# Group sums and dense results stored through ScalarE's DMA queue, by ScalarE itself, instead of through SyncE's

## The diff under test

ScalarE now issues the store of a group in `evacuate`, behind its copy, and the store of a dense result in `out_of_turn`. It reads the row of the store itself, and waits for the store before and for its own copy. The semaphores `summed_free` and `d_out_free`, by which SyncE told ScalarE that a buffer was free, are gone. SyncE keeps the tile loads, the record loads and the stores of built blocks, in a plain loop. In hop 1 the loads of records now stand ahead of the stores of a block. The end of a hop waits for the last stores.

```diff
             def evacuate(h, i, g, n, s):
                 slot = s % U
-                act.wait_ge(summed_free, i * g + (BEFORE[h] + n + 1))
                 act.wait_ge(group_done, i * g + (BEFORE[h] + n + 1 + U))
                 nc.scalar.copy(summed[:, slot, 0:width[h]], acc[s % 2][0:WIN, 0:width[h]]).then_inc(evacuated, 1)
+                start = act.value_load(base_i[0:1, bass.ds(i * g + (FIRST[h] + n), 1)], min_val=0, max_val=N - 1)
+                act.wait_ge(stored, i * (16 * g) + 16 * (BEFORE[h] + n + 1))
+                act.wait_ge(evacuated, i * g + (BEFORE[h] + n + 2))
+                act.dma_start(agg[h][bass.ds(start, WIN), :], summed[:, slot, 0:width[h]]).then_inc(stored, 16)
...
             def out_of_turn(h, i, k, n, b, cols):
-                act.wait_ge(d_out_free, i * k + (TURNS_BEFORE[h] + n + 1))
                 act.wait_ge(d_turned, i * k + (TURNS_BEFORE[h] + n + 1))
                 nc.scalar.copy(d_out[0:cols, b, :], d_back[0:cols, 0:D]).then_inc(d_out_ready, 1)
+                act.wait_ge(d_stored, i * (16 * k) + 16 * (TURNS_BEFORE[h] + n + 1))
+                act.wait_ge(d_out_ready, i * k + (TURNS_BEFORE[h] + n + 1))
+                at = 0 if h in FLY else BN
+                act.dma_start(dense_sum[bass.ds(i * (k * cols) + (at + n * cols), cols), :], d_out[0:cols, b, :]
+                              ).then_inc(d_stored, 16)
...
                         for n, g, k, g0, k0 in phases(h):          # SyncE, hops 2 and 3
                             with sp.Fori(0, n) as i:
-                                for s in range(g):
-                                    for q in share(s, g, SUBS * k):
-                                        b, t = q // SUBS, q % SUBS
-                                        if k0 + b + 1 < UNITS[h]:
-                                            load_sub(h, i, k, k0 + b + 1, t)
-                                        if t == 0 and b > 0:
-                                            store_result(h, i, k, k0 + b - 1, (b - 1) % 2, SB)
-                                        if t == SUBS - 1 and b > 0:
-                                            result_stored(h, i, k, k0 + b - 1)
-                                    store_group(h, i, g, g0 + s, s % U)
-                                store_result(h, i, k, k0 + k - 1, (k - 1) % 2, SB)
-                                result_stored(h, i, k, k0 + k - 1)
+                                for q in range(SUBS * k):
+                                    b, t = q // SUBS, q % SUBS
+                                    if k0 + b + 1 < UNITS[h]:
+                                        load_sub(h, i, k, k0 + b + 1, t)
```

More of the change, by code:

```diff
@@ L244, in gnn_kernel @@
         stored = sem("stored")
-        summed_free = sem("summed_free")
         agg_in = sem("agg_in")
@@ L275, in gnn_kernel @@
         d_stored = sem("d_stored")
-        d_out_free = sem("d_out_free")
         class General:
@@ L311, in gnn_kernel @@
         PRE_SUBS = SUBS
-        PRE_OUT = 2
         def phases(h):
@@ L372, in _ @@
                 sp.dma_start(agg[h][N:NN, :], summed[0:NN - N, 0, 0:width[h]]).then_inc(pads_stored, 16)
[L374 to L379, removed]
             def load_records(h, m, b):
@@ L385, in load_records @@
                              ).then_inc(rec_load[b], 16)
[L387 to L396, removed]
             def load_sub(h, i, k, b, t):
@@ L495, in _ @@
                             with sp.Fori(0, n) as i:
[L496 to L515, removed]
@@ new lines, in _ @@
+                                for b in range(k):
+                                    sp.wait_ge(hot_ready, i * (QUADS * k) + QUADS * (BLOCKS_BEFORE[h] + k0 + b + 1))
+                                    load_records(h, i * k + (k0 + b + 2), b % 2)
+                                    if h == 1:
+                                        sp.wait_ge(a_there, i * (QUADS * k) + (QUADS * (BLOCKS_BEFORE[h] + k0 + b + 1)
+                                                                               + PRE_THERE))
+                                        for q, part in enumerate(PARTS):
+                                            sp.dma_start(a_dram[q][bass.ds(i * k + (k0 + b), 1), :, :, :]
+                                                         .rearrange("b p c n -> (b p) (c n)"),
+                                                         a_blk[b % 2][:, part.start * LOS:part.stop * LOS, :]
+                                                         .rearrange("p c n -> p (c n)")).then_inc(a_stored[b % 2], 16)
@@ L520, in _ @@
                             for b in range(2):
-                                sp.wait_ge(a_stored[b], 16 * BLOCKS)
+                                sp.wait_ge(a_stored[b], 16 * BLOCKS + 32)
                     sp.wait_ge(idx_ready, BEFORE[h] + U * h + GROUPS[h] + U)
+                    sp.wait_ge(stored, 16 * (BEFORE[h] + GROUPS[h] + 1))
                     if h == 1:
@@ L526, in _ @@
                     else:
+                        sp.wait_ge(d_stored, 16 * (TURNS_BEFORE[h] + UNITS[h] + 1))
                         cut = SPLIT[h]
@@ L566, in _ @@
             pool.sem_inc(group_done, U)
-            pool.sem_inc(summed_free, U)
+            pool.sem_inc(stored, 16)
+            pool.sem_inc(a_stored[0], 32)
+            pool.sem_inc(a_stored[1], 32)
+            pool.sem_inc(d_stored, 16)
             pool.sem_inc(evacuated, 1)
@@ L689, in keep_quad @@
                         act.wait_ge(applied, i * k + (FLY_BEFORE[h] + n + 1))
-                    elif n >= 2:
-                        act.wait_ge(a_stored[n % 2], i * (16 * k) + 32 * (n // 2))
+                    else:
+                        act.wait_ge(a_stored[n % 2], i * (16 * k) + 32 * (n // 2 + 1))
                 act.wait_ge(built, i * (QUADS * k) + (QUADS * (BLOCKS_BEFORE[h] + n) + j + 1 + PRE_BUILT))
@@ L795, in _ @@
             pe.sem_inc(sub_done, PRE_SUBS)
-            pe.sem_inc(d_out_free, PRE_OUT)
             def project(first):
```

## The program it belongs to

```python
h = jnp.maximum(_layernorm(x, axis=-1), 0.0)
x = x + segment_sum(h[src], dst)                                           # hop 0
h = jnp.maximum(_layernorm(x, axis=-1), 0.0)
m = (proj[etype, src] + h_bias) * attention     # proj[r] = h @ weight[r]
x = x + segment_sum(m, dst) + h @ loop_weight                              # hop 1
h = jnp.maximum(_layernorm(x, axis=-1), 0.0)
for _ in range(2):                                                         # hops 2 and 3
    h = segment_sum(norm[:, None] * h[row], col)  # norm from degrees and edge_weight
x = x + elu(h @ W.T + b)
h = jnp.maximum(_layernorm(x, axis=-1), 0.0)
pa = sigmoid(edge_attr @ ps_w.T)
x = x + segment_sum(pa * (h * cj)[src], dst) * ci                          # hop 4
```

## Baseline

| what | value |
|---|---|
| median of 3 runs | 13947.05 us (13923.06 to 13958.22) |
| the profiled execution's own time | 13956.05 us |
| its span in the profile | 13954.2 us |
| busy: PE, DVE, ACT, POOL | 9808.9, 7895.2, 3732.6, 9085.6 us |
| chain by engine | POOL 24%, DMA 22%, PE 21%, issue 15%, SPq 6% |
| chain by line, the largest | POOL rows L584 24%; DMA agg<-summed 18%; PE bank L875 12% |
| L852 matmuls, idle before, for tile loads | 1462.5 us |
| L842 matmuls, idle before, for ACT rows L676 | 1108.8 us |
| SPq L379 waiting for DMA agg<-summed | 5359.2 us, 1768 times |

### Its profile

One profiled execution on the slowest core, in us unless ns is written; L12 is line 12 of the kernel. 1 busy time (PEld: TensorE's weight loads), 2 busy tenths in 40 slices (PEclk: granted clock), 3 DMA queues, 4 the chain that ended last, 5 costly groups with the idle time before them and its releaser, 6 DMA issues.

```text
span 13954.2 us, 338061 instructions
## 1 busy us (share of the span) xinstructions
PE 9808.9 (70%) x100358; PEld 8098.9 (58%) x100358; DVE 7895.2 (57%) x33887; ACT 3732.6 (27%) x10785; POOL 9085.6 (65%) x9275
## 2 busy tenths in 40 slices
PE   0888888776776767776756666656666658888887
PEld 0666666455665656655645555545555546666665
DVE  3677777487777777777751111111111157777776
ACT  0444444144444444444420000000000012222222
POOL 1777777177777777777755555555555527777776
PEclk9999999577777777777778888888888869999999
DMA  6211111354444454554466677677666721111112
GB/s 166 46 34 34 34 34 34 89 156 147 145 144 145 145 151 145 147 147 145 145 202 232 229 233 235 229 229 235 227 232 228 234 77 31 31 31 31 31 31 45
DMA packets 1141461, 1844.40 MB, mean 132 GB/s; under 512 B 514329, under 2 KB 726422, under 8 KB 1104454
## 3 DMA queue, kind: packets, MB, share of 16 engines
q1 hardware_dynamic: 607594, 1388.15, 28.6%
q0 software_dynamic: 297312, 309.50, 12.1%
q10 hardware_dynamic: 235504, 133.48, 3.6%
HBM read 1324.27 MB, written 542.05 MB: 134 GB/s over the span
## 4 chain that ended last, share of the span: by engine, by line
POOL 24%; DMA 22%; PE 21%; issue 15%; SPq 6%; DVE 5%; ACT 4%; ACTq 2%; POOLq 0%; DVEq 0%
POOL rows L584 24%; DMA agg<-summed 18%; PE bank L875 12%; ACT rows L676 4%; PE bank L842 4%; SPq L403 3%; SPq L375 2%; DMA wide<-a_dram 1%; PE bank L852 1%; PE bank L815 1%; PE bank L846 1%; DVE attr L1075 1%; DVE hot L1159 1%; DMA rows<-table,idx_now 1%; DMA wide<-agg 1%
## 5 line engine op out<-in xcount | busy, mean ns | idle before, releaser
L584 POOL DMA_INDIRECT rows<-table,idx_now x9175 | 9001.7, 981 | 4540.6 <-issue 3365.1
L852 PE MATMUL bank<-wide,hs 128*64 128x64 f32 (+1 forms) x60368 | 3743.2, 272 | 1696.6 <-DMA wide<-a_dram 1462.5
L852 PEld LDWEIGHTS bank<-wide,hs 128*64 128x64 f32 x60368 | 3123.2, 152 | 2283.8 <-DMA wide<-a_dram 1584.0
L875 PE MATMUL bank<-hot 128*128 128x196 f32 (+1 forms) x16448 | 4051.3, 385 | 204.5 <-DVE hot L1159 156.7
L693 ACT COPY wide<-bank 128x392 f32<-128x392 f32 x4928 | 2390.0, 486 | 3710.0 <-PE bank L875 3638.7
L875 PEld LDWEIGHTS bank<-hot 128*128 128x128 f32 (+1 forms) x16448 | 2985.7, 210 | 565.8 <-DVE hot L1159 274.6
L842 PE MATMUL bank<-rows,pick 128*64 128x64 f32 (+1 forms) x18350 | 1556.1, 237 | 1678.2 <-ACT rows L676 1108.8
L1123 DVE TENSOR_SCALAR carry<-iota_col,carry_at 64x1 f32<-64x1 f32 x1835 | 370.0, 202 | 4039.6 <-PE bank L846 4010.4
L1159 DVE TENSOR_SCALAR hot<-iota_row,rec 128x196 f32<-128x196 f32 x6592 | 2635.4, 400 | 0.0
L842 PEld LDWEIGHTS bank<-rows,pick 128*64 128x64 f32 x18350 | 1361.8, 149 | 2072.4 <-ACT rows L676 1339.8
L1158 DVE TENSOR_SCALAR hot<-iota_row,rec 128x128 f32<-128x128 f32 x6592 | 1869.5, 284 | 32.4 <-issue 17.8
(11 more groups left out here) (143 smaller groups left out, 1854.2 us busy)
## 6 DMA issues: line engine op xcount, KB each, us to landing
wide<-a_dram SPq DMA_DIRECT2D x896, 896.0 KB
a_dram<-wide SPq DMA_DIRECT2D x128, 1792.0 KB
a_dram<-wide SPq DMA_DIRECT2D x128, 1344.0 KB
rows<-table,idx_now POOLq DMA_INDIRECT x9175
attr<-in_edge_attr ACTq DMA_DIRECT2D x126, 800.0 KB
table<-wide SPq DMA_DIRECT2D x49, 512.0 KB, 3.2
agg<-summed SPq DMA_DIRECT2D x1210, 16.0 KB
table<-hs SPq DMA_DIRECT2D x4, 3136.0 KB, 8.8
```

The lines of the kernel that those rows point to most:

```text
L584: pool.indirect_dma_start(out=rows[:, slot, k, 0:D], out_offset=None, in_=table[h], in_offset=bass.IndirectOffsetOnAxis(ap=idx_now[:, slot ...
L852: return nc.tensor.matmul(d_acc[b][half, 0:cols], hs[:, c, :], block_c, start=(c < 2), stop=(c >= NC - 2))
L875: last = nc.tensor.matmul(build[j % 2][:, t * KEYS:(t + 1) * KEYS], hot_of[:, j % RING, t, 0:P], hot_of[:, j % RING, t, P:P + KEYS], start ...
```

## Forecast, written ahead of the run

SyncE was taken to bound hops 2 and 3, through store flights and landing waits ahead of tile loads. 13947 - 800 (hops 2 and 3) + 250 (hop 1) = about 13400 us, between 13000 and 13750.

## On the chip

New time over old: 0.961, so faster.

The kernel with the change takes 13403.16 us (median of 4 runs, 13397.07 to 13404.12) against 13945.47 us before (median of 4 runs): a ratio of 0.961, with a 95% interval from 0.9596 to 0.9624. The profiled span fell from 13954.2 to 13401.7 us.

The account below looks back on a forecast made before the run.

Parts of the forecast that it names:

- both mechanisms: Hops 2 and 3: SyncE's stores and landing waits move off, saving about 800 us; hop 1: ScalarE's added work costs 250 us.
- the gain: Hops 2 and 3: SyncE reloads tiles as they come free; 480 groups save 1.7 us each, about 800 us.
- the loss: Hop 1: ScalarE gets some 1.1 us more per group, counted as 0.4 us over 625 groups, 250 us.
- the allowance: Hops 2 and 3: 6.8 us expected per group, above the gathers' 6.2 us, as the DMA engines' 5.9 us lies close.
- The way to a slower kernel: Hop 1 loses 940 us, DMA engines limit the streamed hops' saving to 580 us: about 14300 us; chance of slower 0.08.

## Looking back

### Why the prediction was right, and where two sizes in it were off

The time was forecast as 13400 us and came out as 13403.16 us, 542 us below the kernel before. The kernel got faster because SyncE, in hops 2 and 3, no longer waits for a store to land before it issues the next tile loads; that is worth 952 us. It would have been faster still, had the change not cost hop 1 406 us, 349 of them by the place of ScalarE's stores. The direction and both mechanisms were forecast, but the closeness is partly luck: the gain was put at 800 us and the loss at 250 us, and the two errors nearly cancelled.

**The gain: SyncE's wait for a group's store to land, in hops 2 and 3, held back the tile loads behind it in program order.** This was forecast, and it is shown. Between 7300 and 9000 us, in hop 2 of the kernel before, SyncE waited 1037.5 us for landings and TensorE 565.0 us for tiles; after the change neither wait is seen. With the change made in hops 2 and 3 alone the kernel took 12988.05 us, so these hops carry the whole gain. With SyncE's stores left on SyncE's queue, and only the wait for a landing moved behind the next tile loads, it took 13004.65 us, with the same 1577 and 1550 us in hops 2 and 3 as the change. The wait's place in SyncE's program was the cause; the queue and the engine hardly matter. The Trainium skill, in "DMA: Bandwidth & Descriptors", section "Issuing engines are not separate DMA queues", says that transfers started by several engines run on the same 16 DMA engines, and that starting them on several engines at once saves only the sequencer's time for starting them. The run with the store left on SyncE's queue agrees: it gained as much.

**The size of the gain.** The forecast put a group of hops 2 and 3 at 8.5 us before and 6.8 us after, with an allowance for two limits that lie close together, the gathers (6.2 us) and the DMA engines (5.9 us). Its stretch for the 8.5 us begins at 7100 us, ahead of the end of hop 1 at 7161 us. A stretch within hop 2, before (busy us of PE, PEld, DVE, ACT, POOL, each with its instructions; granted clock; DMA share; GB/s):

```profile
7300.00:9000.00 1700.00, 1078.97 (x13304) 983.70 (x13300) 303.67 (x1435) 68.42 (x315) 986.80 (x1040) 0.83 0.70 231
```

Five of GpSimd's gathers make a group, so a group took 1700 / (1040 / 5) = 8.17 us before, and the DMA engines' part was 0.70 of that, 5.7 us. After the change it took 1300 / (1041 / 5) = 6.24 us: the gathers alone set the pace, at 1.25 us each, while the DMA engines went to 0.89 busy and 307 GB/s with little loss to the gathers. The term that was mis-sized is the allowance: 0.6 us were put there, and next to nothing was needed. Over both hops the saving was 952 / 480 = 1.98 us per group instead of 1.7.

**The loss: ScalarE's time for the store in hop 1.** ScalarE got a register load, a wait for its own copy and an issue between a group's copy and the next copies of built quads, which TensorE needs to go on. This too was forecast. In one group of each trace, ScalarE's idle time behind a group's copy is 0.66 us before:

```profile
5010.66 0.21 ACT L683 COPY summed<-bank 64x65 f32<-64x65 f32 x1 [1.14 <-PE bank L846]
5011.52 0.49 ACT L693 COPY wide<-bank 128x392 f32<-128x392 f32 x1 [0.66 <-PE bank L875]
```

and 1.40 us after, the store issue (0.50 us) within it:

```profile
5019.31 0.21 ACT L649 COPY summed<-bank 64x65 f32<-64x65 f32 x1 [1.84 <-PE bank L819]
5020.23 0.50 ACTq L653 DMA_DIRECT2D agg<-summed  x1
5020.91 0.49 ACT L663 COPY wide<-bank 128x392 f32<-128x392 f32 x1 [1.40 <-PE bank L848]
```

Over all groups between 3000 and 6800 us (552 groups before, 506 after) the median of this time went from 0.98 to 1.40 us.

With the same stores issued one step later, behind the next group's scaling, where ScalarE waits for TensorE's sum anyway, hop 1 fell from 5055 to 4706 us (4649 before the change). With one more register load of 0.46 us at the old place it rose to 5437 us.

**The size of the loss.** The loss was put at 0.4 us per group, because TensorE can build two quads ahead; it was 406 / 625 = 0.65 us. Two things were in it, and the forecast had only the first. Engines by stretch and TensorE's waits, hop 1 (3000:6800), before and then after (a wait: line, what it waited for, us, times, longest):

```profile
3000.00:6800.00 3800.00, 2666.76 (x13686) 2278.16 (x13687) 2861.00 (x11700) 1648.18 (x5189) 2840.68 (x2770) 0.77 0.50 146
...
PE bank L842 <- ACT rows L676: 979.0, 552, 1.8
PE bank L875 <- DVE hot L1159: 125.4, 119, 3.3
PE bank L875 <- ACT wide L693: 26.4, 33, 1.6
```

```profile
3000.00:6800.00 3800.00, 2616.26 (x12554) 2225.77 (x12555) 2638.84 (x10729) 1501.56 (x4759) 2598.85 (x2533) 0.71 0.45 134
...
PE bank L815 <- ACT rows L643: 897.0, 506, 1.8
PE bank L848 <- ACT wide L663: 214.0, 188, 2.2
PE bank L848 <- DVE hot L1132: 72.3, 58, 2.5
```

The stretch holds 2770 / 5 = 554 groups before and 2533 / 5 = 507 after. TensorE's time per group, in us, from these rows and from the same rows of two more kernels:

| TensorE, per group of hop 1 | before | after | after, all stores one step later | after, one more register load |
|---|---|---|---|---|
| matmuls | 4.81 | 5.16 | 4.93 | 5.38 |
| waits for rows that ScalarE scales | 1.77 | 1.77 | 1.75 | 1.77 |
| waits for VectorE's one-hot rows | 0.23 | 0.14 | 0.20 | 0.48 |
| waits for ScalarE's copies out of its banks | 0.05 | 0.42 | 0.06 | 0.46 |
| the whole group | 6.86 | 7.50 | 6.96 | 8.10 |
| granted clock | 0.77 | 0.71 | 0.76 | 0.69 |

TensorE's wait for copies rose by 0.37 us per group, about the forecast 0.4. But its matmuls also took 0.35 us longer, which the forecast had put at nothing; 0.08 us less waiting for VectorE leaves 0.64 us. The rows add up to the whole group within 0.02 us. Matmul time and clock moved against each other: their product is 3.67 to 3.75 us in all four kernels. So in the kernel after TensorE spent more of its time at the lower of its two levels (1.2 and 2.4 GHz). Why the clock fell is not shown. More waiting alone does not explain it: with 9 of 10 stores issued one step later, TensorE waited for copies 0.37 us per group as well, but in 78 waits of up to 6.0 us in place of 188 of up to 2.2 us, and the clock was 0.77.

**The way to a slower kernel did not come.** It supposed that group stores would stand behind the attr loads in ScalarE's queue and cost hop 1 1.5 us per group. In hop 1 ScalarE's waits for landings sum to 101.2 us in 3800 us, 0.2 us per group, and they all lie ahead of the gates' activation, at the group behind the store of a built block; none is seen behind an attr load. Hops 0 and 4 hid ScalarE's extra work, as forecast: 2507 and 2667 us against 2512 and 2668.

### What to carry to other kernels

When one engine's program issues both small stores and the loads that feed the kernel, look at where it waits for a store to land: moving that wait behind the next loads gave here as much as moving the store to another engine, and cost the other engine nothing. Work that is moved to an engine with much idle time is free only where that idle time lies, so put it ahead of a wait that the engine has anyway; an idle share over the whole stretch (ScalarE was 43% busy in hop 1) does not say so. Change a loop's form in an experiment as little as possible, and read the experiment's own trace before its time.

### What was not expected of the hardware

- A loop's jump back on ScalarE took 0.3 us in the kernel after, and 6.3 us in every round in the kernel whose loop had its first round peeled off. In the kernel that kept the loop and moved every store of hop 1 it took 0.3 us again. The profile names nothing that was being waited for. The Trainium skill, in "Runtime: NRT & Kernel Launch", section "Instruction fetch mechanics", says that a taken branch to a target outside the loaded window of instructions waits for their fetch by DMA. The traces agree as far as they go: between 3000 and 6800 us the queue that loads instructions carried 511 packets (4.19 MB) in 51 rounds of the peeled loop, ten per round, against 275 packets (2.25 MB) in 55 rounds of the kept loop, five per round. That the jump waited for one of them is likely, but not shown.
- The time that one engine's delay costs can be more than the delay: 0.46 us more on ScalarE made a group of hop 1 0.61 us longer. By TensorE's account that is 0.34 us more waiting for VectorE, 0.22 us longer matmuls, at a granted clock of 0.69 against 0.71, and 0.04 us more waiting for ScalarE's copies.
- The issue of a store takes the same time on both queues: a median of 484 ns on SyncE before, 489 ns on ScalarE after (in hop 1).
